# Eight dense source chunks in place of seven in a fused graph network, and count blocks begun by one-column products

## The chip, the cores and the metric

The program runs on one core of a Trainium2 chip. The metric is the device time of one execution in microseconds. The kernel before took 5922.31 us in the median of three runs (5917.29 to 5926.24). The engines are TensorE (PE; its weight loads are shown apart as PEld), VectorE (DVE), ScalarE (ACT), GpSimd (POOL) and SyncE (SP); each works through its own list of instructions and they meet at semaphores.

## What is computed

One graph convolution and four relational graph convolutions over N = 3125 nodes and E = 100000 edges, with D = 256 features and R = 4 edge types. `dst` is skewed: it is drawn as 3125 u squared. Cut to what matters:

```python
def _L0_gnn_ref(x, W, edge_index):
    src, dst = edge_index
    h = x @ W
    deg = segment_sum(ones_like(dst), dst, N)
    s = where(deg > 0, rsqrt(maximum(deg, 1)), 0.0)
    return segment_sum(h[src] * (s[src] * s[dst])[:, None], dst, N)

def _rgcn_layer(X, W, root, bias, gamma, beta, src, dst, etype, inv_deg):
    h = einsum('ni,rio->rno', X, W)                  # 4 relations
    agg = segment_sum(h[etype, src] * inv_deg[:, None], dst, N)
    out = layernorm(agg + X @ root + bias) * gamma + beta
    return elu(out) + X

x = _layernorm(x + _L0_gnn_ref(x, W0, edge_index))
y = x
for l in range(4): y = _rgcn_layer(y, W[l], root[l], bias[l], ...)
x = _layernorm(x + y)
```

## The kernel before

**Stages.** The first 890 us sort the edges by the 128-node window of their destination (NW = 25 windows), spread them over tiles of 128 edges and compute h of the first layer. Until about 1393 us the counts of the dense edges are built. Then come five message layers, q = 0 (the plain convolution) to q = 4, of about 875 us each, and between them about 30 us in which the caches of the next layer are loaded.

**Two kinds of edges.** For each set of destinations the edges whose sources lie in the K = 7 most used chunks of 128 sources are dense: they are counted once, into blocks of counts (source in chunk by relation and destination), and in each layer a block is multiplied with the chunk's rows of h, kept in SBUF (`dense_product`, L738: K * R = 28 products per window and layer, 128 x 128 times 128 x 256 in float32, which is two passes each on PE). All other edges are sparse: NT = 588 tiles, for each of which POOL gathers 128 rows of h from HBM (L586, a ring of 20 slots), DVE makes a 128 x 128 edge matrix (L1412, 12 tiles ahead), PE multiplies the two (L761, 8 slots in PSUM), and DVE adds the product to the window's sum in SBUF (L1433). DT = 318 tiles hold the dense edges; they are gone through only in the build.

**Building the counts.** 100 sets (25 windows times H = 4 groups of up to KH = 2 chunks) are counted one after the other. For each of the 318 tiles PE reads from a table whether the tile opens a new set, and runs `end_set` (one column) and `begin_set` (512 columns of zeros) for both chunks, at an address that is NOWHERE where nothing is to be done; then two products count the tile's edges (L843). `end_set` raises s_built, for which PE itself, DVE (a ring of OH = 4 pairs of one-hot matrices, L1391 and L1393) and ACT wait. ACT copies a full set from PSUM (L938, two copies), and SP stores it. Between the pairs DVE makes part of the sparse tiles' edge weights (L1379).

**A layer.** PE goes through the tiles in order; a table of steps hangs other work between them. In a window of 23 or 24 tiles the dense products are spread over the 16 tiles from the window's second on (`dense_tile`), the transposes of the window before (L684) stand at the 15th, the products for the next layer's h (L692) at the 19th to 22nd, the root products and the bias (L702, L705) early in the window after next. The first dense product of a window waits for s_dense: DVE must have added the PSUM banks of the window before (`dense_added`, L1575, four operations; L1570, one, in layer 0). dense_added stands in DVE's order behind the add of tile done_at - DA, counted from the window's end. POOL issues the gather of tile n once the tile n - 20 is done (s_mm). SP refills each chunk's block for the next window when its four products are done (s_used), 256 KB each.

Of the kernel before, what the change touches and what calls it, by code (L numbers as in the profile page):

```python
# [19 lines left out]
def build_program(nc, x, src, dst, etype, w0, weights, roots, biases, gammas, betas, out,  # L20
# [9 lines left out]
    P = 128  # L30
# [8 lines left out]
    K = 7  # L39
# [20 lines left out]
    DA = 5  # L60
# [27 lines left out]
    with ctx:  # L88
# [40 lines left out]
        d_key = sb("d_key", [P, DT])  # L129
        d_slot = sb("d_slot", [P, DT])  # L130
# [10 lines left out]
        hout = sb("hout", [P, CW, R * D])  # L141
        eps_col = sb("eps_col", [P, 1])
# [12 lines left out]
        hcaches = [hcache[:, c, :, :] for c in range(KA)] + [h_late]  # L155
        assert K <= len(hcache0) and K <= len(hcaches)
        turns = (hout[0:1, 1, D:R * D].bitcast(i32), hout[0:1, 3, D:R * D].bitcast(i32))
        TURNS = (R - 1) * D // 4
# [62 lines left out]
        def small(p, cols, dt=f32, slot=0):  # L221
# [5 lines left out]
        after_i = small(1, DT, i32)  # L227
        is_new = msg[0:1, 8:12, :].rearrange("p a b -> p (a b)")[:, 0:DT].bitcast(i32)
        turns_i = msg[0:1, 0:8, :].rearrange("p a b -> p (a b)")[:, 0:4 * DT].bitcast(i32)
        after_of, set_of, open_of, shut_of = (  # L230
            turns_i.rearrange("p (t v) -> p t v", v=4)[:, :, k] for k in range(4))
# [18 lines left out]
        size_key = sb("size_key", [P, NW])  # L250
        place = sb("place", [P, NW])
        order = sb("order", [P, NW])
        order_step = sb("order_step", [P, NW])
# [344 lines left out]
        def _(pe):  # L598
# [210 lines left out]
            def begin_set(at):  # L809
                return pe.matmul(cols(psum, at, R * P), zeros16[:, 0:P], zeros16[:, :],  # L810
                                 start=True, stop=False)

            def end_set(at):
                return pe.matmul(cols(psum, at, 1), zeros16[:, 0:P], zeros16[:, 0:1],
                                 start=False, stop=True)

            def build_counts():
                for c in range(KH):
                    begin_set(NOWHERE + c * R * P)
                    begin_set(c * R * P)  # L820
                for t in range(DT):
                    k = t % FEW
                    if k == 0:
                        turn = []
                        for u in range(t, min(DT, t + FEW), 2):
                            few = slice(4 * (u % TURNS), 4 * (u % TURNS + 2))
                            _, two = nc.values_load_multi_w_load_instructions(
                                turns[u // TURNS][0:1, few], engines=[mybir.EngineType.PE],
                                min_val=0, max_val=NOWHERE,
                                skip_runtime_bounds_check_because="a count, 0, AW or NOWHERE")  # L830
                            turn += two
                    after, at, opened, shut = turn[4 * k:4 * k + 4]
# [810 lines left out]
```

## Time and profile before

| what | us |
|---|---|
| median of three runs (range) | 5922.31 (5917.29 to 5926.24) |
| profiled execution, its own time | 5923.9 |
| its span, first to last instruction | 5922.1 |
| sorting, h of the first layer | 0 to 889 |
| building the counts | 889 to 1393 |
| layers 0 to 4, first to last tile | 872, 875, 877, 878, 872 |
| boundaries between them | about 30 each |
| mean granted clock of TensorE | 0.917 of full speed |

Busy time is the time in which an engine has an instruction of its own running. Register, branch and semaphore instructions are not counted, and the ends of matrix products are modelled. A stretch's row gives the busy time of each engine in it; a timeline's row gives an instruction's start, length, engine, line, operation, tiles and, in brackets, the idle time ahead of it with what ended it ("issue" is a wait for nothing that the profile shows).

### The profile page before, as it was taken

To read this page: it belongs to the slowest core of one execution; us is meant where nothing else is said; L and a number is where in the kernel's file an instruction comes from. 1 tells how busy PE (TensorE), PEld (TensorE's weight loads), DVE (VectorE), ACT (ScalarE), POOL (GpSimd) and SP (SyncE) were. 2 spreads that over 40 slices of the span, in tenths; PEclk is the share of its full clock that TensorE was granted. 3 is DMA by queue.
4 is the path that set the end of the run, shared out by engine and by line. 5 is a ranking of instruction groups with operands and counts; after the bars stand their busy time and mean duration, and the time that the engine had idled before them with its cause. 6 is when DMAs were issued, how large, how long until landed. Compare 5 with 4: busy or idle time off the path is not lost.

```text
span 5922.1 us, 79991 instructions
## 1 busy us (share of the span) xinstructions
PE 4783.4 (81%) x20415; PEld 3440.9 (58%) x20415; DVE 3683.8 (62%) x9969; ACT 1417.9 (24%) x3629; POOL 3269.8 (55%) x3256
## 2 busy tenths in 40 slices
PE   5878876777888887888887888887888887777776
PEld 4544432345666665666665666665666665566555
DVE  7998885565666664555554555554555555556665
ACT  1046653213555451111111111111111111011001
POOL 0058871003666664666664666665666664666664
PEclk8999997999999998999998999998899998888888
DMA  1000015312555546555555555545555555444444
GB/s 49 1 1 1 1 23 225 146 58 94 160 157 160 159 155 172 159 158 157 155 158 152 161 156 158 158 157 158 154 158 157 158 158 151 140 141 145 144 140 126
DMA packets 398886, 772.61 MB, mean 130 GB/s; under 512 B 77328, under 2 KB 166114, under 8 KB 398425
## 3 DMA queue, kind: packets, MB, share of 16 engines
q0 software_dynamic: 150720, 386.19, 24.1%
q1 hardware_dynamic: 246824, 380.53, 18.6%
q8 instruction: 162, 2.65, 0.2%
q10 hardware_dynamic: 1008, 1.84, 0.1%
q14 instruction: 172, 1.40, 0.1%
HBM read 652.04 MB, written 115.89 MB: 130 GB/s over the span
## 4 chain that ended last, share of the span: by engine, by line
PE 66%; issue 15%; DVE 10%; another core or an unknown queue 4%; ACT 2%; DVEq 1%; DMA 1%; POOL 0%; SPq 0%; ACTq 0%
PE psum L738 25%; PE psum L761 21%; PE psum L692 6%; PE psum L810 3%; PE psum L843 2%; PE psum L796 2%; DVE arena L1433 2%; DVE arena L1306 2%; PE psum L702 2%; DVE arena L1293 2%; PE psum L705 1%; DVE arena L1241 1%; PE psum L624 1%; PE psum L684 1%
## 5 line engine op out<-in xcount | busy, mean ns | idle before, releaser
L586 POOL DMA_INDIRECT msg<-h_table,g_rel x1880 | 1797.7, 956 | 1081.1 <-issue 439.7
L1433 DVE TENSOR_TENSOR arena<-arena,psum 128x256 f32 x2940 | 1224.9, 417 | 1474.7 <-PE psum L761 1093.8
L761 PE MATMUL psum<-msg,emat 128*128 128x256 f32 x4704 | 1444.1, 403 | 142.8 <-issue 76.0
L761 PEld LDWEIGHTS psum<-msg,emat 128*128 128x128 f32 x4704 | 939.7, 202 | 463.8 <-issue 286.7
L738 PE MATMUL psum<-arena,emat 128*128 128x256 f32 x3200 | 946.4, 416 | 283.6 <-issue 283.0
L1412 DVE TENSOR_SCALAR emat<-iota,node,weight 128x128 f32<-128x128 f32 x2352 | 864.3, 369 | 126.3 <-issue 40.3
L738 PEld LDWEIGHTS psum<-arena,emat 128*128 128x128 f32 x3200 | 651.6, 208 | 445.4 <-issue 350.5
L586 POOL DMA_INDIRECT msg<-h_table,g_src x472 | 457.8, 970 | 724.8 <-PE psum L761 582.8
L568 POOL DMA_INDIRECT placed_rows<-leaving,idx x300 | 440.1, 1467 | 423.5 <-issue 416.9
L586 POOL DMA_INDIRECT hout<-h_table,g_rel x472 | 451.6, 957 | 295.8 <-issue 106.3
L796 PE MATMUL psum<-arena,emat 125*128 125x453 f16 x2000 | 448.4, 358 | 86.0 <-DVE arena L1306 86.0
L1379 DVE SCALAR_TENSOR_TENSOR found<-iota,key,arena 128x512 f16<-128x512 f32 x588 | 440.9, 750 | 83.8 <-issue 30.6
L692 PE MATMUL psum<-w_sb,xt 128*128 128x512 f32 x800 | 430.6, 627 | 59.1 <-issue 50.4
L738 PE MATMUL psum<-arena,more_blocks 128*128 128x256 f32 x1600 | 430.8, 381 | 7.6 <-issue 7.2
L761 PE MATMUL psum<-hout,emat 128*128 128x256 f32 x1176 | 364.0, 404 | 32.5 <-issue 13.9
L1031 ACT ACTIVATE emat<-emat,arena 125x128 f16<-125x128 f16 x1000 | 303.0, 387 | 214.6 <-DVE emat L1285 214.6
L738 PEld LDWEIGHTS psum<-arena,more_blocks 128*128 128x128 f32 x1600 | 305.3, 191 | 54.4 <-issue 12.9
L796 PEld LDWEIGHTS psum<-arena,emat 125*128 125x128 f16 x2000 | 163.5, 98 | 261.4 <-DVE arena L1306 145.8
L738 PE MATMUL psum<-hout,more_blocks 128*128 128x256 f32 x1000 | 302.2, 409 | 2.5 <-issue 2.4
L1002 ACT ACTIVATE emat<-hout,ones 128x128 f32<-128x128 f32 x588 | 210.8, 395 | 377.8 <-PE psum L761 286.2
L761 PEld LDWEIGHTS psum<-hout,emat 128*128 128x128 f32 x1176 | 235.4, 203 | 110.3 <-issue 67.3
L912 ACT COPY hout<-psum 128x512 f32<-128x512 f32 x200 | 113.3, 583 | 671.4 <-remote 451.1
(253 smaller groups left out, 5392.3 us busy)
## 6 DMA issues: line engine op xcount, KB each, us to landing
emat<-count_blocks SPq DMA_DIRECT2D x496, 256.0 KB
more_blocks<-count_blocks SPq DMA_DIRECT2D x372, 256.0 KB
count_blocks<-emat SPq DMA_DIRECT2D x200, 256.0 KB
h_table<-hout SPq DMA_DIRECT2D x100, 512.0 KB
msg<-h_table,g_rel POOLq DMA_INDIRECT x1880
arena<-h_table SPq DMA_DIRECT2D x24, 512.0 KB
msg<-h_table,g_src POOLq DMA_INDIRECT x472
hout<-h_table,g_rel POOLq DMA_INDIRECT x472
```

Of the source, the lines that this page charges most:

```text
L568: pool.indirect_dma_start(out=placed_dram[:, :], out_offset=bass.IndirectOffsetOnAxis(ap=idx[0:EP, n:n + 1], axis=0), in_=leaving[:, n, :] ...
L586: pool.indirect_dma_start(out=slots[n % RING], out_offset=None, in_=table[:, :], in_offset=bass.IndirectOffsetOnAxis(ap=rows[:, t:t + 1], ...
L692: mm = pe.matmul(win_ps[h][:, :], xt[:, 0, k * P:(k + 1) * P], w_sb[:, k, 2 * h:2 * h + 2, :].rearrange("p r o -> p (r o)"), start=(k == 0 ...
L738: mm = pe.matmul(to, blocks[c][:, r * P:(r + 1) * P], rows, start=(c == 0 and first), stop=(c == K - 1 and last))
L761: pe.matmul(agg_ps[n % NPS], emat[:, n % BODY, :], slots[n % RING], start=True, stop=True).then_inc(s_mm, 1)
L796: pe.matmul(ps[half][:, 0:HB], slot[:, n, :], tile_hot[:, n, half * HB:(half + 1) * HB], start=False, stop=False)
L810: return pe.matmul(cols(psum, at, R * P), zeros16[:, 0:P], zeros16[:, :], start=True, stop=False)
L1002: act.activation(emat[:, t % BODY, :], square[:, i * P:(i + 1) * P], ACT.Relu, bias=ones[:, 0:1], scale=-1.0).then_inc(s_em, 1)
L1031: a = act.activation(slot[:, n, :], lane_hot[:, b, m, :], ACT.Copy, scale=val[:, bass.ds(i * SU + k, 1)])
L1379: return dve.scalar_tensor_tensor(found[:, :, :], key_v, key[:, t:t + 1], inv_v[:, :, bass.ds(w, 1), :].rearrange("p r w d -> p r (w d)"), ...
L1412: dve.tensor_scalar(emat[:, n % BODY, :], iota[:, 0:P], node[:, t:t + 1], weight[:, t:t + 1], ALU.is_equal, ALU.mult).then_inc(s_em, 1)
L1433: dve.tensor_tensor(a, a, agg_ps[n % NPS], ALU.add).then_inc(s_acc, 1)
```

## The change

K goes from 7 to 8, so NDE rises from 28000 to 32000 edges, DT from 318 to 350 and NT falls from 588 to 556 (their sum stays 906); a window has 22 or 23 sparse tiles, 32 dense products over the same 16 tiles, and 8 blocks to refill. The eighth chunk's rows of h lie in a new tile, `h_more`, and some small tables share memory to make room for it. DA goes from 5 to 4. In the build, `end_set` is gone and `begin_set` is one column wide with start and stop set; the counts themselves raise s_built, PE no longer waits for s_built, and the table has three numbers a tile in place of four, loaded once per four tiles.

```diff
-    K = 7
+    K = 8
-    DA = 5
+    DA = 4
...
+        h_more = sb("h_more", [P, R, D])
+        hcache0 = hcache0 + [h_more[:, 0, :]]
+        hcaches = [hcache[:, c, :, :] for c in range(KA)] + [h_late, h_more[:, :, :]]
...
             def begin_set(at):
-                return pe.matmul(cols(psum, at, R * P), zeros16[:, 0:P], zeros16[:, :],
-                                 start=True, stop=False)
-
-            def end_set(at):
                 return pe.matmul(cols(psum, at, 1), zeros16[:, 0:P], zeros16[:, 0:1],
-                                 start=False, stop=True)
+                                 start=True, stop=True)
...
                     if k == 0:
-                        turn = []
-                        for u in range(t, min(DT, t + FEW), 2):
-                            few = slice(4 * (u % TURNS), 4 * (u % TURNS + 2))
-                            _, two = nc.values_load_multi_w_load_instructions(
-                                turns[u // TURNS][0:1, few], engines=[mybir.EngineType.PE],
+                        few = slice(3 * (t % TURNS), 3 * (t % TURNS + min(FEW, DT - t)))
+                        _, turn = nc.values_load_multi_w_load_instructions(
+                            turns[t // TURNS][0:1, few], engines=[mybir.EngineType.PE],
...
                         pe.wait_ge(s_free, after & 127)
                         for c in range(KH):
-                            mm = end_set(shut + c * R * P if c else shut)
-                            if c == KH - 1:
-                                mm.then_inc(s_built, 1)
                             begin_set(opened + c * R * P if c else opened)
-                        pe.wait_ge(s_built, t)
                     pe.wait_ge(s_oh, t + 1)
                     for c in range(KH):
-                        pe.matmul(cols(psum, at + c * R * P if c else at, R * P),
-                                  src_hot[t % OH][:, c * P:(c + 1) * P], key_hot[t % OH],
-                                  start=False, stop=False)
+                        mm = pe.matmul(cols(psum, at + c * R * P if c else at, R * P),
+                                       src_hot[t % OH][:, c * P:(c + 1) * P], key_hot[t % OH],
+                                       start=False, stop=True, skip_group_check=True)
+                    mm.then_inc(s_built, 1)
```

PE in the build, the start of a group of four count tiles before (psum is the counts' place, emat holds the one-hot pairs, hout the table of numbers); the second count follows the last row shown:

```order
L827 TENSOR_LOAD hout x2
L834 REGISTER_ALU
L814 ISA [waits s_free]
L814 MATMUL psum<-zeros 128x1
L810 ISA
L810 MATMUL psum<-zeros 128x512
L814 ISA
L814 MATMUL psum<-zeros 128x1
L810 ISA
L810 MATMUL psum<-zeros 128x512
L843 ISA [waits s_oh,s_built]
L843 MATMUL psum<-emat 128x512
```

The same place now (the lines have moved: 812 opens, 833 counts):

```order
L822 TENSOR_LOAD hout
L828 REGISTER_ALU
L812 ISA [waits s_free]
L812 MATMUL psum<-zeros 128x1
L812 ISA
L812 MATMUL psum<-zeros 128x1
L833 ISA [waits s_oh]
L833 MATMUL psum<-emat 128x512
L833 ISA
L833 MATMUL psum<-emat 128x512
```

Both 512-column openings, both closings, one table load and the wait for s_built are gone.

PE at the start of a window's dense products in a message layer before (arena and emat hold the first chunks' h and blocks, L761 is a sparse tile; the roots L702 and the bias L705 fall between):

```order
L738 MATMUL psum<-arena,emat 128x256 [waits s_counts0,s_dense,s_hc]
L738 MATMUL psum<-arena,emat 128x256
L761 MATMUL psum<-hout,emat 128x256 [waits s_acc,s_msg16,s_em]
L738 MATMUL psum<-arena,emat 128x256 x2
L761 MATMUL psum<-hout,emat 128x256 [waits s_msg17,s_em]
L702 MATMUL psum<-root_sb,xt 128x256 [waits s_root,s_half_out]
L738 MATMUL psum<-arena,emat 128x256 [waits s_counts1]
L738 MATMUL psum<-arena,emat 128x256
L761 MATMUL psum<-hout,emat 128x256 [waits s_acc,s_msg18,s_em]
```

The same place now (L740 is the dense product, L763 the sparse tile):

```order
L740 MATMUL psum<-arena,emat 128x256 [waits s_counts0,s_dense,s_hc]
L740 MATMUL psum<-arena,emat 128x256
L763 MATMUL psum<-msg,emat 128x256 [waits s_acc,s_msg8,s_em]
L740 MATMUL psum<-arena,emat 128x256 x2
L763 MATMUL psum<-msg,emat 128x256 [waits s_msg9,s_em]
L740 MATMUL psum<-arena,emat 128x256 [waits s_counts1]
L740 MATMUL psum<-arena,emat 128x256
L763 MATMUL psum<-msg,emat 128x256 [waits s_acc,s_msg10,s_em]
```

Two products stand ahead of every tile, where it was one or two (28 over 16 tiles).

PE at the end of a window's dense products before (the transposes L684 wait for s_xn, the seventh chunk's h lies in hout):

```order
L738 MATMUL psum<-hout,more_blocks 128x256 [waits s_counts6]
L761 MATMUL psum<-msg,emat 128x256 [waits s_msg9,s_em]
L684 MATMUL psum<-ident,hout 128x128 [waits s_ev,s_xn]
L684 MATMUL psum<-ident,hout 128x128
L738 MATMUL psum<-hout,more_blocks 128x256 x2
L761 MATMUL psum<-msg,emat 128x256 [waits s_acc,s_msg10,s_em]
L738 MATMUL psum<-hout,more_blocks 128x256
L761 MATMUL psum<-msg,emat 128x256 [waits s_msg11,s_em]
```

The same place now:

```order
L763 MATMUL psum<-msg,emat 128x256 [waits s_msg1,s_em]
L686 MATMUL psum<-ident,hout 128x128 [waits s_ev,s_xn]
L686 MATMUL psum<-ident,hout 128x128
L740 MATMUL psum<-h_more,more_blocks 128x256 [waits s_counts7]
L740 MATMUL psum<-h_more,more_blocks 128x256
L763 MATMUL psum<-msg,emat 128x256 [waits s_acc,s_msg2,s_em]
L740 MATMUL psum<-h_more,more_blocks 128x256 x2
L763 MATMUL psum<-msg,emat 128x256 [waits s_msg3,s_em]
```

The transposes keep their place, the last four products are the eighth chunk's, and the stretch ends ahead of the same tile of the window.

## Rows read from the trace of the kernel before

**Rows 1.** The page's busy times: us (share of the span) xinstructions.

```profile
PE 4783.4 (81%) x20415; PEld 3440.9 (58%) x20415; DVE 3683.8 (62%) x9969; ACT 1417.9 (24%) x3629; POOL 3269.8 (55%) x3256
```

**Rows 2.** Stretches: length, then busy PE, PEld, DVE, ACT, POOL; clock, DMA share, GB/s.

```profile
923.00:1055.00 132.00, 96.50 (x467) 46.38 (x468) 69.74 (x242) 50.77 (x95) 1.90 (x2) 0.90 0.51 193
1055.00:1393.00 338.00, 263.22 (x1422) 136.71 (x1420) 208.62 (x731) 53.37 (x100) 0.00 (x0) 0.97 0.21 78
...
2274.00:2306.00 32.00, 15.11 (x33) 6.93 (x31) 13.47 (x43) 4.55 (x10) 3.77 (x4) 0.74 0.19 66
...
3210.00:4087.00 877.00, 744.77 (x2943) 578.05 (x2943) 494.81 (x1446) 131.88 (x213) 558.42 (x584) 0.93 0.53 160
...
5022.00:5894.00 872.00, 666.12 (x2573) 524.34 (x2574) 517.10 (x1562) 85.73 (x120) 560.20 (x585) 0.87 0.48 143
```

**Rows 3.** Timeline of PE in the build, late part: start, length, instruction, idle before.

```profile
1194.64 0.17 PE L814 MATMUL psum<-zeros 128*128 128x1 f16 x1 [1.72 <-issue]
...
1195.73 0.17 PE L814 MATMUL psum<-zeros 128*128 128x1 f16 x1
...
1200.53 0.17 PE L814 MATMUL psum<-zeros 128*128 128x1 f16 x1 [1.56 <-issue]
...
1206.53 0.17 PE L814 MATMUL psum<-zeros 128*128 128x1 f16 x1 [1.76 <-issue]
```

**Rows 4.** Groups of instructions from 1055 to 1393: busy, mean ns, idle before.

```profile
L843 PE MATMUL psum<-emat 128*128 128x512 f16 x474 | 147.9, 394 | 0.0
L1379 DVE SCALAR_TENSOR_TENSOR found<-iota,key,arena 128x512 f16<-128x512 f32 x132 | 98.6, 747 | 19.6 <-issue 19.6
...
L938 ACT COPY emat<-psum 128x512 f32<-128x512 f32 x100 | 53.7, 589 | 285.6 <-PE psum L814 284.6 <-DMA count_blocks<-emat 1.0
```

**Rows 5.** Timeline of PE in layer 2, from one window's last dense product on.

```profile
3597.35 0.59 PE L738 MATMUL psum<-hout,more_blocks 128*128 128x256 f32 x2
3597.78 1.46 PE L761 MATMUL psum<-msg,emat 128*128 128x256 f32 x6
...
3608.85 1.10 PE L738 MATMUL psum<-arena,emat 128*128 128x256 f32 x4 [3.60 <-issue]
```

**Rows 6.** Timeline of DVE in the same stretch.

```profile
3598.27 0.42 DVE L1433 TENSOR_TENSOR arena<-arena,psum 128x256 f32 x1 [2.42 <-PE psum L761]
...
3598.99 0.41 DVE L1433 TENSOR_TENSOR arena<-arena,psum 128x256 f32 x1
...
3606.34 0.48 DVE L1575 SCALAR_TENSOR_TENSOR arena<-psum,inv,arena 128x256 f32 x1 [0.28 <-issue]
...
3607.63 1.11 DVE L1575 SCALAR_TENSOR_TENSOR arena<-psum,inv,arena 128x256 f32 x2 [0.15 <-issue]
```

**Rows 7.** Timeline of PE in layer 4, one window's dense stretch and the next start.

```profile
5111.54 1.25 PE L738 MATMUL psum<-arena,emat 128*128 128x256 f32 x4
...
5130.18 0.59 PE L761 MATMUL psum<-msg,emat 128*128 128x256 f32 x2
...
5142.12 1.50 PE L738 MATMUL psum<-arena,emat 128*128 128x256 f32 x4 [3.06 <-issue]
```

**Rows 8.** Timeline of POOL in layer 2: gathers.

```profile
3571.71 0.94 POOL L586 DMA_INDIRECT msg<-h_table,g_rel  x1 [1.84 <-PE psum L761]
3572.96 0.95 POOL L586 DMA_INDIRECT msg<-h_table,g_rel  x1 [0.31 <-issue]
...
3586.42 0.95 POOL L586 DMA_INDIRECT msg<-h_table,g_rel  x1 [1.99 <-PE psum L761]
...
3598.33 0.94 POOL L586 DMA_INDIRECT msg<-h_table,g_rel  x1 [1.91 <-PE psum L761]
```

**Rows 9.** What waited for what from 3300 to 4000: us, times, longest.

```profile
PE psum L738 <- issue: 53.7, 22, 4.4
...
PE psum L684 <- DVE hout L1523: 26.7, 10, 4.4
```

**Rows 10.** DMA issues of the page: the cache loads.

```profile
arena<-h_table SPq DMA_DIRECT2D x24, 512.0 KB
```

More of the change, by code:

```diff
@@ L128, in build_program @@
         zeros16 = sb("zeros16", [P, R * P], f16)
-        d_key = sb("d_key", [P, DT])
-        d_slot = sb("d_slot", [P, DT])
         end_i = sb("end_i", [1, ND], i32)
@@ L141, in build_program @@
         hout = sb("hout", [P, CW, R * D])
+        d_key, d_slot = (hout[:, 0, D + k * DT:D + (k + 1) * DT] for k in range(2))
+        assert D + 2 * DT <= R * D
         eps_col = sb("eps_col", [P, 1])
@@ L225, in small @@
             return a if dt is f32 else a.bitcast(dt)
-        after_i = small(1, DT, i32)
+        after_i = small(1, DT, i32, slot=4)
         is_new = msg[0:1, 8:12, :].rearrange("p a b -> p (a b)")[:, 0:DT].bitcast(i32)
-        turns_i = msg[0:1, 0:8, :].rearrange("p a b -> p (a b)")[:, 0:4 * DT].bitcast(i32)
-        after_of, set_of, open_of, shut_of = (
-            turns_i.rearrange("p (t v) -> p t v", v=4)[:, :, k] for k in range(4))
+        turns_i = msg[0:1, 0:8, :].rearrange("p a b -> p (a b)")[:, 0:3 * DT].bitcast(i32)
+        after_of, set_of, open_of = (
+            turns_i.rearrange("p (t v) -> p t v", v=3)[:, :, k] for k in range(3))
         before16 = small(EP, EP // 2 + 1, f16)[:, 0:EP]
@@ L249, in build_program @@
         d_pick = small(ND, ND, slot=4)
-        size_key = sb("size_key", [P, NW])
-        place = sb("place", [P, NW])
+        size_key = small(P, NW, slot=1)
+        place = small(P, NW, slot=1)
         order = sb("order", [P, NW])
-        order_step = sb("order_step", [P, NW])
+        order_step = small(P, NW, slot=1)
         leaving = sb("leaving", [EP, 2 * SS, 2])
@@ L823, in build_counts @@
                     if k == 0:
-                        turn = []
-                        for u in range(t, min(DT, t + FEW), 2):
-                            few = slice(4 * (u % TURNS), 4 * (u % TURNS + 2))
-                            _, two = nc.values_load_multi_w_load_instructions(
-                                turns[u // TURNS][0:1, few], engines=[mybir.EngineType.PE],
[L829 to L832, printed above, removed]
+                        few = slice(3 * (t % TURNS), 3 * (t % TURNS + min(FEW, DT - t)))
+                        _, turn = nc.values_load_multi_w_load_instructions(
+                            turns[t // TURNS][0:1, few], engines=[mybir.EngineType.PE],
+                            min_val=0, max_val=NOWHERE,
+                            skip_runtime_bounds_check_because="a count, 0, AW or NOWHERE")
+                    after, at, opened = turn[3 * k:3 * k + 3]
                     if t:
@@ L1358, in _ @@
                                            ALU.is_equal, ALU.mult))
-                    done(dve.tensor_tensor(d_slot[:, :], d_slot[:, :], part, ALU.add))
+                    done(dve.tensor_tensor(d_slot, d_slot, part, ALU.add))
             dve.sem_inc(s_decoded, 1)
```

20 lines of the change are left out of this document (5 added, 15 removed).

## The prediction

> **What bounds the kernel now.** I read the busy shares first. TensorE (PE) leads with 81%, then VectorE (DVE) 62%, GpSimd (POOL) 55% [rows 1]. A share is a mean over stages, so I read the stretches next [rows 2]. The change touches two: the building of the count blocks (923 to 1393 us, PE busy 73 to 78%) and the five message layers, about 875 us each and 4.4 ms together. The decisive thing there is to compare layer 2 with layer 4. Layer 4 has no window products and no transposes: PE is busy 666 us in place of 745, yet the layer takes 872 us in place of 877. So PE's work as such is not what a layer's length follows. POOL's busy time is the same in both (558 and 560 us).
>
> Then the timelines of one window. In layer 2 the last dense product starts at 3597.35, the next window's first one at 3608.85 after 3.60 us of idle time [rows 5]; DVE's dense_added runs from 3606.34 to 3608.74 [rows 6]. So PE restarts 0.1 us after DVE has emptied the PSUM banks: a closed loop of dense stretch, wait for DVE, dense_added, next stretch. In layer 4 it closes in the same way: stretch from 5111.54 to 5130.18 (18.6 us), restart at 5142.12, so 11.9 us of waiting [rows 7]. Why does DVE come so late? Its adds arrive in bunches: it idles 2.42 us to 3598.27 for PE, then takes add after add every 0.72 us [rows 6]. POOL resumes at 3571.71, 3586.42 and 3598.33 after 1.84 to 1.99 us of waiting for the same tiles, and otherwise issues a gather every 1.25 us with 0.3 us between them [rows 8]; the third resumption, at 3598.33, is the one at which DVE's bunch starts. PE's completions thus seem to become visible mostly when POOL stops for them, late by up to the distance of two such stops. That is my reading, inferred from three stops; it is not settled.
>
> **Part 1, the build.** Before, each of 318 count tiles has on PE two one-column closings, two 512-column openings and two 512-column counts, and a wait for the closing (s_built) ahead of the counts. Four tiles take 1.0 us each (1194.64 to 1195.73 the first) and then PE idles 1.56 to 1.76 us at the register loads: 5.9 to 6.0 us per four, 1.48 us each [rows 3]. Over 1055 to 1393 there are 474 counts, so 237 tiles in 338 us, 1.43 us each [rows 2, 4]. After, a tile has two one-column openings and two counts, one register load in place of two per four tiles, no wait for its own closing, and there are 350 tiles.
>
> Each 512-column pass costs about 0.22 us of the array, so a tile loses 0.44 us of passes and keeps 0.56 to 0.71 us (between the passes alone and 1.0 us times 5 of 7 sequencer rows). With a load gap of 0.8 us (half) to 1.76 us (whole) per four, PE needs 0.76 to 1.15 us a tile. DVE gives a floor: busy 208.6 us for 237 tiles, 0.88 us each [rows 2], of which the early edge weights are 132 at 0.75 us [rows 4]. I take 1.0 us, nearer to DVE's floor, since both engines then run tightly coupled. Some 260 of the 350 tiles lie in the part where sets are large: 260 us in place of 338, a gain of 78; at 0.93 us a tile 96, at 1.15 us 39. In the first 132 us sets hold one or two tiles and ScalarE's flush (two copies of 589 ns a set, [rows 4]) and its stores rule; there s_built now comes with the count itself and not one tile later, so a flush starts sooner. I take 12 us there, between 0 and 30. **Build: -90 us, between -39 and -126.** If I am wrong on PE, DVE is late next, then the flush.
>
> **Part 2, the layers.** Per window 4 dense products are added and 1.28 tiles dropped. A product is two passes of 0.215 us (3597.35 to 3597.78, [rows 5]): 4 cost 1.72 us, 215 us over 125 windows. The dropped tiles are 160 in all. Each drops a gather (1.25 us of POOL), two passes (0.43 us of PE) and about 0.72 us of DVE. Nothing in the trace shows a tile's worth alone, so I bound it: nothing (if the loop holds no dropped tile), or the whole pace of 877 / 588 = 1.49 us, 238 us in all. The 16 tile positions of the dense stretch are the same before and after, so the 4 products lie on the loop: +1.72 us. Against that stand three gains.
>
> First, dense_added stands after the 18th tile of a short and the 19th of a long window in both kernels (DA is lowered with the window's length); long windows fall from 13 of 25 to 6 of 25, 0.28 of a tile or 0.41 us. Second, the lateness. In layer 2 POOL is busy 558.4 us and spends 584 x 0.30 = 175 us between gathers; the remaining 144 us at about 1.63 us a stop (1.84 to 1.99 less 0.30) are 88 stops, one per 10.0 us. With 556 gathers POOL needs 698 us; in a layer of 865 us 167 us are left, 102 stops, one per 8.5 us. Half a distance is 0.75 us, and a bunch is then 5.5 and not 6.7 tiles, 1.2 x 0.72 = 0.86 us less to catch up: together -1.6 us. Third, PE waits 26.7 us at the transposes (L684) in 700 us or 20 windows [rows 9], 1.3 us a window; by the same lateness, 15% less is 0.2 us. Sum: 1.72 - 0.41 - 1.6 - 0.2 = -0.49 us a window, **about -60 us over 125 windows**, from a range of -238 to +215. PE, busy 745 of 877 us, would then be busy about 774 of 865: there is room, but little, so I don't go further towards the whole pace.
>
> **Part 3, small things.** The cache load at four layer boundaries grows by 512 KB (24 such loads before, [rows 10]; a boundary is 32 us, [rows 2]); at most 3 us each, I take 2: **+8 us**. The refill grows from 7 to 8 blocks a window on SP, and all of them are asked for a window ahead: nothing, or with that cover gone a wait at the eighth chunk's first product. The 3 dropped DVE operations on one partition and one more pass of the loops over chunks cancel within a microsecond or two.
>
> **Sum.** 5923.9 (span 5922.1 and 1.8 around it) - 90 - 60 + 8 = 5782 us; the median of the runs is 1.6 us below the profiled one, so 5780 us.
>
> **Rivals.**
> *The loop keeps its wait* (slower). If the wait from the last dense product to the next window's first (11.5 us in layer 2, 11.9 in layer 4) doesn't shrink, the products lengthen each window by 1.72 us and the dropped tiles, which lie in the wait, buy 0.41 us at most: +164 to +215 us. With the build and the boundaries: 5998 to 6047. For it: the loop is closed to 0.1 us in both windows shown. Against it: layer 4's shorter stretch was made up by a longer wait, so the wait is elastic. It ends slower once the layers grow by over 0.75 us a window.
> *PE's idle time stays* (slower). PE's own work grows by 100 products less 32 tiles a layer, 68 x 0.43 = 29 us, 147 us in all; if its 132 idle us a layer are latency and stay, 5924 + 147 - 90 + 8 = 5989. Against it: layer 4 has 79 us less of PE work and is 5 us shorter.
> *The tiles set the pace.* Then the layers follow the number of tiles: -238 us, 5604. For it: layers with unequal PE work and equal gathers take equal time. Against it: PE would have to be busy 774 of 829 us while it waits at the dense gate 53.7 us in 700 [rows 9].
> *DVE sets the pace.* A tile takes 0.72 us off DVE, 160 tiles 115 us: 5727. Against it: DVE is busy 495 of 877 us. The Trainium skill ("Perfetto Trace Analysis", Identifying the Most-Contended Engine) says that matmul busy time tells little of TensorE's headroom and that weight-load busy time should be taken instead; that is 58% here and puts DVE's 62% first [rows 1]. By that rule the dropped tiles are the gain and the added products are nearly free, which is this rival; the rows of DVE's idle time speak against it.
> *The build doesn't do what it says*: DVE or the flush holds it where it was, with 350 tiles in place of 318. Gain 0 to 39 us, so 5830 to 5872.
>
> **How the numbers follow.** Chances: forecast 0.55 (layers -130 to +10), tiles' pace 0.15, DVE's 0.04, build without gain 0.06, PE's idle time stays 0.14, loop keeps its wait 0.06. The last two end slower: 0.20. About 0.05 lies within 0.2% (12 us, about what a measurement of this kernel can tell from no change), where a part of the gain in the build is lost in the layers. The rest, 0.75, is faster. The range from 5640 to 6000 leaves out the loop that keeps its wait and half of the tiles' pace, some 0.14.
>
> **What would show it.** In the profile after: the counting of dense edges (first to last count) some 90 us shorter, at about 1.0 us a tile, DVE with less idle time there; layers of about 862 us, POOL stopping more often and each bunch of DVE shorter; PE's dense stretch longer by 1.7 us and the wait behind it shorter by more. Wrong would be a layer above 880 us (the loop keeps its wait) or below 840 (tiles' pace), a build above 420 us, or waits at the eighth chunk.

## The result, and the profile after

The changed kernel takes 5585.17 us in the median (5580.81 to 5589.18) against 5920.6 us of the kernel before on the same chip: a ratio of 0.9435 with a 95% interval of 0.9424 to 0.9445, 335 us less. I had forecast 5780 us and a range from 5640; the sign is right, the gain is 2.4 times the forecast and the time lies below the range.

Two stages hold all of it (first to last count of the build; first to last add of a layer; the rest between the layers):

| us | before | after | difference | forecast |
|---|---|---|---|---|
| build of the counts | 502.1 | 360.9 | -141 | -90 |
| layers 0 to 4 together | 4388.4 | 4193.3 | -195 | -60 |
| four boundaries together | 108.3 | 109.5 | +1 | +8 |

The busy times of the page of the changed kernel answer to [rows 1]:

```profile
PE 4689.2 (84%) x20583; PEld 3457.0 (62%) x20583; DVE 3572.3 (64%) x9682; ACT 1402.0 (25%) x3565; POOL 3115.6 (56%) x3096
```

Its stretches answer to [rows 2], in the same columns: the early build, the late build, a boundary, layer 2 and layer 4.

```profile
923.00:1055.00 132.00, 96.64 (x477) 44.78 (x475) 97.90 (x355) 64.10 (x120) 3.69 (x4) 0.78 0.66 244
1055.00:1251.00 196.00, 152.41 (x904) 86.09 (x904) 181.57 (x678) 38.38 (x73) 0.00 (x0) 0.99 0.26 100
2097.00:2127.00 30.00, 14.72 (x34) 6.68 (x32) 11.64 (x37) 4.55 (x10) 3.79 (x4) 0.71 0.22 69
2993.00:3835.00 842.00, 751.58 (x3081) 587.12 (x3082) 475.46 (x1383) 132.46 (x213) 527.76 (x553) 0.96 0.56 170
4731.00:5561.00 830.00, 666.82 (x2710) 551.65 (x2711) 500.24 (x1502) 85.72 (x120) 528.94 (x553) 0.87 0.51 154
```

In the late build DVE is busy 182 of 196 us: it is now the bound there, at 0.87 us a count tile (452 counts are 226 tiles; 0.80 us of each DVE is busy). Layer 2 is 35 us shorter than in [rows 2] with 7 us more of PE's busy time in it; 842 us for 556 tiles are 1.51 us a tile, 877 for 588 were 1.49. PE in the build (to compare with [rows 3]) has no wide openings, and 0.64 us of idle time ahead of a group of four:

```profile
1150.06 0.31 PE L812 MATMUL psum<-zeros 128*128 128x1 f16 x2 [0.64 <-issue]
1150.31 0.60 PE L833 MATMUL psum<-emat 128*128 128x512 f16 x2
1150.75 0.20 PE L812 MATMUL psum<-zeros 128*128 128x1 f16 x2
```

PE around two windows' ends in layer 2 (to [rows 5]; L740 is a dense product, L763 a sparse tile):

```profile
3304.87 1.18 PE L763 MATMUL psum<-msg,emat 128*128 128x256 f32 x4
...
3310.92 1.66 PE L740 MATMUL psum<-arena,emat 128*128 128x256 f32 x4 [4.87 <-issue]
...
3334.29 1.03 PE L740 MATMUL psum<-h_more,more_blocks 128*128 128x256 f32 x4
...
3343.33 1.10 PE L740 MATMUL psum<-arena,emat 128*128 128x256 f32 x4 [1.56 <-issue]
```

From one first product to the next are 32.4 us; the stretch is 24.4 us of them, to the end of its last product, and 8.0 lie behind it. What waited for what from 3100 to 3700 us, 600 us or 18 windows (us, times, longest; to [rows 9]):

```profile
DVE arena L1416 <- PE psum L763: 144.2, 79, 4.3
...
PE psum L740 <- issue: 34.7, 15, 4.9
...
PE psum L686 <- DVE hout L1506: 7.8, 4, 3.4
```

The transposes' wait has gone from 1.3 to 0.4 us a window. Over the windows of layers 1 to 3 (but each layer's first) the stretch went from 24.4 to 24.0 us on average and the wait behind it from 10.2 to 8.9; in layer 4 the stretch grew from 21.7 to 22.7 and the wait fell from 12.7 to 9.9. In layers 1 to 4 the loop is still closed to 0.3 us in 83% of the windows or more.

### The profile page after: what moved, and what is told of

The parts are those of the page before. It is cut to its first block, busy times and chain, and to the rows that moved or that the text cites. A ratio compares the mean times of both kernels' runs of the same rounds, so it can differ in the third digit from the quotient of the medians.

```text
span 5587.7 us, 79070 instructions
## 1 busy us (share of the span) xinstructions
PE 4689.2 (84%) x20583; PEld 3457.0 (62%) x20583; DVE 3572.3 (64%) x9682; ACT 1402.0 (25%) x3565; POOL 3115.6 (56%) x3096
## 4 chain that ended last, share of the span: by engine, by line
PE 64%; issue 13%; DVE 12%; another core or an unknown queue 3%; ACT 2%; DMA 2%; DVEq 1%; POOL 0%; SPq 0%; ACTq 0%
PE psum L740 30%; PE psum L763 20%; PE psum L694 6%; PE psum L798 2%; DVE arena L1227 2%; DVE arena L1289 2%; DVE arena L1276 2%; PE psum L704 1%; DVE arena L1416 1%; DVE found L1362 1%; PE psum L707 1%; PE psum L626 1%; DMA count_blocks<-emat 1%; DVE emat L1376 1%
## 5 line engine op out<-in xcount | busy, mean ns | idle before, releaser
L588 POOL DMA_INDIRECT msg<-h_table,g_rel x1776 | 1696.8, 955 | 1061.7 <-issue 413.8
L1416 DVE TENSOR_TENSOR arena<-arena,psum 128x256 f32 x2780 | 1158.3, 417 | 1318.6 <-PE psum L763 999.5
L763 PE MATMUL psum<-msg,emat 128*128 128x256 f32 x4448 | 1336.0, 394 | 87.9 <-issue 27.3
L740 PE MATMUL psum<-arena,emat 128*128 128x256 f32 x3200 | 915.1, 411 | 265.3 <-issue 265.1
L763 PEld LDWEIGHTS psum<-msg,emat 128*128 128x128 f32 x4448 | 871.1, 198 | 357.5 <-issue 223.1
L740 PEld LDWEIGHTS psum<-arena,emat 128*128 128x128 f32 x3200 | 645.8, 206 | 425.3 <-issue 332.0
L1395 DVE TENSOR_SCALAR emat<-iota,node,weight 128x128 f32<-128x128 f32 x2224 | 825.0, 373 | 121.1 <-issue 40.2
L588 POOL DMA_INDIRECT msg<-h_table,g_src x448 | 434.6, 970 | 582.0 <-PE psum L763 461.6
L1362 DVE SCALAR_TENSOR_TENSOR found<-iota,key,arena 128x512 f16<-128x512 f32 x556 | 417.5, 751 | 83.6 <-issue 34.8
L740 PE MATMUL psum<-arena,more_blocks 128*128 128x256 f32 x1600 | 412.0, 380 | 1.3 <-issue 1.1
L763 PE MATMUL psum<-hout,emat 128*128 128x256 f32 x1112 | 338.5, 396 | 19.0 <-DMA hout<-h_table,g_rel 10.0
L740 PEld LDWEIGHTS psum<-arena,more_blocks 128*128 128x128 f32 x1600 | 304.6, 191 | 45.1 <-issue 3.3
L763 PEld LDWEIGHTS psum<-hout,emat 128*128 128x128 f32 x1112 | 218.6, 198 | 89.8 <-issue 56.2
L740 PE MATMUL psum<-h_more,more_blocks 128*128 128x256 f32 x1000 | 264.8, 389 | 0.1
```

Source lines behind the costliest of these rows:

```text
L588: pool.indirect_dma_start(out=slots[n % RING], out_offset=None, in_=table[:, :], in_offset=bass.IndirectOffsetOnAxis(ap=rows[:, t:t + 1], ...
L740: mm = pe.matmul(to, blocks[c][:, r * P:(r + 1) * P], rows, start=(c == 0 and first), stop=(c == K - 1 and last))
L763: pe.matmul(agg_ps[n % NPS], emat[:, n % BODY, :], slots[n % RING], start=True, stop=True).then_inc(s_mm, 1)
L1362: return dve.scalar_tensor_tensor(found[:, :, :], key_v, key[:, t:t + 1], inv_v[:, :, bass.ds(w, 1), :].rearrange("p r w d -> p r (w d)"), ...
L1395: dve.tensor_scalar(emat[:, n % BODY, :], iota[:, 0:P], node[:, t:t + 1], weight[:, t:t + 1], ALU.is_equal, ALU.mult).then_inc(s_em, 1)
L1416: dve.tensor_tensor(a, a, agg_ps[n % NPS], ALU.add).then_inc(s_acc, 1)
```

## Experiments on the layers

The kernel before takes 5861 to 5865 us on the chips on which these ran, so I compare each time by its ratio to the kernel before, and stages with stages of runs on these chips. There the layers 1 to 4 of the kernel before, left as they are in e1, take 3457 us together, and those of the changed kernel, left as they are in e2, e7, e8, e12 and e15 to e17, 3298 to 3315 us.

**Which half brings what (e1, e2).** The two halves of the change apart:

```diff
-    K = 8
+    K = 7
-    DA = 4
+    DA = 5
```

> The changed kernel with seven chunks again (K = 7, DA = 5, 588 sparse tiles, 318 count tiles): the new way of building the counts alone. If the build is held by VectorE's 0.87 us a tile plus the slower start, as in the changed kernel (361 us for 350 tiles), 318 tiles take about 330 us in place of 502: 5750 us, and the five layers keep their 872 to 878 us. If part of the build's gain came with the eighth chunk, it is nearer to my forecast for the build, 5920 - 90 = 5830 us.

The ratio is 0.9742 (0.9725 to 0.9758): 5707.9 against 5860.6, 153 us. The build takes 356 us; 330 were expected. The expectation took off 32 tiles at 0.87 us. But only some 20 of them stand behind the 50th set, and the 51st is copied from 1029 us on, no sooner than in the changed kernel (1024). Late in the build DVE is the bound here too, at 0.90 us a tile (839 rows of PE are 210 tiles):

```profile
1055.00:1243.00 188.00, 143.19 (x839) 79.61 (x839) 176.71 (x654) 39.63 (x74) 0.00 (x0) 0.98 0.29 107
```

e2 is the changed kernel with `begin_set`, `end_set`, the loads and the wait of the old `build_counts`.

> Eight chunks with the old build (512-column openings, closings, two loads, the wait for the closing). The build at 1.43 to 1.58 us a tile takes about 550 us (350 tiles for 318), 48 us more than before. If the layers' gain is theirs alone they take 830 to 842 us as in the changed kernel, 193 us less in all: 5920 + 48 - 193 = 5775 us. If the layers gained from something the new build left behind, they are back at 860 or more and the time is above 5850 us.

Its ratio is 0.9759 (0.9743 to 0.9775), 144 us; the build takes 543.5 us and the five layers 4121 against 4317 in e1, 196 less. So each half gains by itself. The layers' gain is the same with either build; the build's gain is about 150 us at 318 count tiles (e1) and 183 at 350 (543.5 to 361), so the two single gains, 153 and 144 us, add up to less than the whole change brings.

**The price of a product and of a tile (e3, e4).** e3 has the changed kernel's tiles with the old number of products:

```diff
...
-                    for i in range(K * R):
+                    for i in range((K - 1) * R):
                         put(work, dense_tile(j, i), lambda j=j, i=i: dense_product(q, j, i))
```

> The changed kernel without the dense products of the eighth chunk (left out of the computation): 556 sparse tiles, 28 products a window over the same 16 tiles; the eighth block is still refilled. Theory A, the tiles set the pace and the products are free: 5585 us, layers 830 to 842. Theory B, the closed loop of dense stretch and dense_added with a wait of fixed length: 4 x 0.43 = 1.72 us less in each of 125 windows, 5370 us. Theory C, my forecast's elastic wait: half or less of that, 5480 to 5585 us.

e4 has the old tiles with the new number of products:

```diff
...
-                    for i in range(K * R):
+                    for i in range((K + 1) * R):
                         put(work, dense_tile(j, i), lambda j=j, i=i: dense_product(q, j, i))
```

> The kernel before with the last chunk's four products made twice (so the sums are not the reference's): 588 sparse tiles, 32 products a window over the same 16 tiles. Theory A: 5920 us, layers 872 to 878. Theory B: 1.72 us more in each of 125 windows, 6135 us. Theory C: in between, 5960 to 6060 us.

The ratios are 0.9390 (0.9375 to 0.9406) and 1.0042 (1.0025 to 1.0059). Layers 1 to 4 together, us:

| | 28 products a window | 32 products | price of 400 products |
|---|---|---|---|
| 588 tiles a layer | 3457 (e1) | 3476 (e4) | +19 |
| 556 tiles a layer | 3290 (e3) | 3298 (e2) | +8 |
| price of 128 tiles | 167 | 178 | |

A product costs 0.02 to 0.05 us, not the 0.43 us for which it holds PE; a tile costs 1.30 to 1.39 us. Layer 2 of e4 (3194 to 4065) and of e1 (3038 to 3902), in the columns of [rows 2]; first e4:

```profile
3194.00:4065.00 871.00, 775.07 (x3150) 605.76 (x3150) 501.96 (x1456) 132.20 (x213) 553.82 (x581) 0.95 0.53 159
```

and e1:

```profile
3038.00:3902.00 864.00, 742.30 (x2950) 573.88 (x2950) 499.34 (x1455) 132.31 (x213) 553.72 (x582) 0.94 0.55 160
```

33 us more of PE's work fit into 7 us more of time. Theory B, the closed loop with a fixed wait, asked for +172 us in four layers, and falls.

**Does the place in the loop matter? (e11)**

```diff
-    DA = 4
+    DA = 2
```

> The changed kernel with DA = 2: dense_added stands two tiles later in VectorE's order (behind the 20th and 21st tile). If the closed loop of dense stretch and dense_added sets the pace, each window grows by two tiles' pace or by the two adds and edge matrices ahead of it, 1.4 to 2.9 us, 125 windows: 175 to 360 us. If the gathers set it (A1), the wait merely moves and the time stays within 30 us.

The ratio is 0.9486 (0.9464 to 0.9509), and layers 1 to 4 take 3342 us, 27 to 44 us above the unchanged ones: 0.3 to 0.4 us a window for two tiles' delay. A loop that is closed in most windows is not what sets the pace; its wait gives way.

**What in a tile costs 1.3 us? (e5, e6, e10, e9)** e5 gathers 64 rows, e6 and e10 add a memset to GpSimd behind each gather, e9 leaves every second gather out:

```diff
+                    some = P if n < RING else P // 2
...
-                        out=slots[n % RING], out_offset=None, in_=table[:, :],
-                        in_offset=bass.IndirectOffsetOnAxis(ap=rows[:, t:t + 1], axis=0)
+                        out=slots[n % RING][0:some, :], out_offset=None, in_=table[:, :],
+                        in_offset=bass.IndirectOffsetOnAxis(ap=rows[0:some, t:t + 1], axis=0)
```

> The changed kernel with 64 of the 128 rows gathered per tile from the second round of the ring on (half of the rows are left out, the other half of a slot stays stale): same tiles, products and adds, only GpSimd's work per gather and the gathered bytes change. Theory A1, GpSimd's gathers set the layers' pace (1.26 us each plus the stops): the pitch falls well below 1.26 us and the layers shrink until PE holds them, to about 780 us each, 250 to 300 us in all. Theory A2, a tile's price lies with PE, DVE and the closed loop, and the gathers are hidden: less than 50 us in all. If the pitch stays at 1.26 us the run tells nothing.

```diff
                     ).then_inc(s_msg[n % RING], 16)
+                    if n:
+                        pool.wait_ge(s_tick, n)
+                    pool.memset(tick[:, :], 0.0).then_inc(s_tick, 1)
```

> The changed kernel with one tiny memset (one element) on GpSimd behind each gather, some 0.1 to 0.4 us of GpSimd's time a tile and no DMA. Theory A1: each tile costs that much more, 2780 x 0.2 = 560 us more, between 280 and 1100. Theory A2: the 90 stops a layer (1.3 us each above the usual 0.3) take it up, so little or nothing until 0.2 us a tile are used up.

Neither moved the gathers' pitch as meant, so neither decides between A1 and A2. In e5 GpSimd's row for a gather is 0.90 us in place of 0.95 although half of the rows are gone, and in e6 the memset (0.09 us) fits into the 0.3 us that stand between two gathers anyway. The ratios are 0.9415 (0.9399 to 0.9431) and 0.9446 (0.9430 to 0.9462), layers 1 to 4 take 3305 and 3313 us. One thing e5 does show: half of the gathered bytes buys nothing. And the rows don't come too late: in layer 2 PE waits 0.6 us in all for gathered rows in the changed kernel, 0.9 us in e1.

e10 uses 128 x 256 elements for the memset, in layers 1 to 4:

> The changed kernel with a memset of 128 x 256 on GpSimd behind each gather of layers 1 to 4 (its time is not yet seen here; the pitch of the gathers will tell). Theory A1: each layer grows by 556 times what the pitch grows above 1.26 us. Theory A2: the first 0.2 us a tile (90 stops of 1.3 us above the usual gap, 117 us a layer) cost nothing.

GpSimd in layer 2 of e10:

```profile
3501.24 0.33 POOL L596 MEMSET zeros<- 128x256 f16 x1
3501.74 0.95 POOL L589 DMA_INDIRECT msg<-h_table,g_rel  x1 [0.17 <-issue]
```

A gather every 1.45 us now, and only 4 to 14 stops above 0.6 us in a layer, where the changed kernel has 87 to 96. The ratio is 0.9421 (0.9405 to 0.9436), layers 1 to 4 take 3299 us: nothing. A1, by which GpSimd's own time sets the pace, falls: 0.2 us more a gather cost nothing.

In e9 PE's wait for a slot counts only the gathers that are left:

```diff
+        def skipped(n):
+            return n >= NT and n % NT >= RING and n % 2 == 1
...
+                    if skipped(n):
+                        continue
                     pool.indirect_dma_start(
...
-                    pe.wait_ge(s_msg[n % RING], (n // RING + 1) * 16)
+                    pe.wait_ge(s_msg[n % RING], 16 * sum(not skipped(m) for m in range(n % RING, n + 1, RING)))
```

> The changed kernel with every second gather of layers 1 to 4 left out from the 21st tile on (the slot keeps its old rows): same tiles, products, edge matrices and adds; GpSimd issues half as many gathers. Theory A1, gathers and their stops set the layers' pace: with 290 gathers GpSimd needs 365 us a layer, PE's 750 busy us become the bound, layers 1 to 4 fall from 827 to 780 us or less (layer 0 stays). Theory A2, a tile's price lies with PE, DVE and the closed loop: layers 1 to 4 stay within 10 us of 827. Theory A3, completions reach VectorE late only while GpSimd issues: the wait behind the dense stretch falls from 9 us to 5 or less, and the same 780 us or less follow.

The ratio is 0.8743 (0.8728 to 0.8758); layers 1 to 4 take 2892 us, more than 400 us less than with all gathers. PE in layer 2 of e9 from one stretch to the next (L745 dense products, L768 sparse tiles), and the layer as a stretch:

```profile
3223.89 1.03 PE L745 MATMUL psum<-h_more,more_blocks 128*128 128x256 f32 x4
...
3231.21 1.03 PE L745 MATMUL psum<-arena,emat 128*128 128x256 f32 x4
```

```profile
2875.00:3607.00 732.00, 720.19 (x3086) 579.92 (x3086) 475.62 (x1391) 132.79 (x213) 266.48 (x281) 0.99 0.47 145
```

No idle time stands ahead of the stretch, and PE is busy 720 of 732 us: this layer is PE's own work but for 12 us, with the same products, tiles and adds. The mean time from the end of a tile's product to the start of its add (all tiles of layers 1 to 4) is 2.1 us here, 5.2 in the changed kernel and 5.9 in the kernel before. VectorE's own queue is part of that; of the adds alone ahead of which VectorE idled more than 0.3 us, the product that they waited for had ended 0.4 us before on average here, 4.2 in the changed kernel.

**As many gathers as the change drops, and no tile (e13).** The kernel before with every 17th gather left out:

```diff
+        def skipped(n):
+            return n >= NT and n % NT >= RING and n % NT % 17 == 0
...
+                    if skipped(n):
+                        continue
                     pool.indirect_dma_start(
```

> The kernel before with every 17th gather of layers 1 to 4 left out (33 of 588; the slot keeps its old rows), all tiles, products, edge matrices and adds kept. Theory G, a dropped tile's price is its gather's: layers 1 to 4 each lose about what they lost by the change, 33 x 1.2 to 1.5 = 40 to 50 us of 865. Theory T, the price is the tile's work on PE and DVE and half the gathers merely took GpSimd far from its limit: less than 15 us a layer.

The ratio is 0.9738 (0.9722 to 0.9754). Layers 1 to 4 take 3305 us against 3457 in e1: 152 us for 132 gathers, 1.15 us each, and about what the changed kernel's layers take there with 128 tiles fewer. Layer 2:

```profile
3154.00:3983.00 829.00, 723.23 (x2950) 562.21 (x2950) 497.94 (x1455) 132.18 (x213) 523.83 (x548) 0.96 0.54 162
```

So most of the price of a dropped tile, 1.15 of 1.30 to 1.39 us, is its gather's; the product, the edge matrix and the add that go with it are worth the small rest.

**The gathers, or a busy GpSimd? (e14)** e9 with two memsets of 128 x 512 in the place of each gather left out:

> Half of the gathers of layers 1 to 4 as in the run with half gathers, but GpSimd runs two memsets of 128 x 512 in the place of each one left out, so that it is about as busy as with all gathers. If it is the gathers (their issue or their transfers) that make PE's completions late, layers 1 to 3 stay at 730 us. If it is GpSimd being busy, they go back towards 827 us.

```profile
2879.00:3607.00 728.00, 719.53 (x3086) 579.88 (x3086) 483.42 (x1390) 132.81 (x213) 555.29 (x817) 0.99 0.49 146
```

GpSimd is busy 555 us, as in e1, and the layer stays at 728 us; the ratio is 0.8706 (0.8692 to 0.8721). It is the gathers themselves that keep PE's completions from VectorE, not GpSimd being at work.

The traces' records of semaphore updates show where the time is lost. Products end at least 0.43 us apart, but in layers 1 to 4 of the changed kernel 627 of the 1939 recorded updates of s_mm come less than 0.15 us behind the one before; in e9 6 of 2052, in e14 2 of 1885. Of the products before the idle 4.87 us shown above, the last ends at 3306.05; five updates then come between 3309.72 and 3310.00, and GpSimd, which had stopped at 3308.09, goes on at 3309.98. Half of the adds ahead of which VectorE idled start within 0.14 us of an update. So the update itself comes late and in bunches, and VectorE answers it at once.

## Experiments on the build

All are the changed kernel with a part of the old build put back; the layers stay.

**One at a time (e7, e8, e15).**

```diff
-                return pe.matmul(cols(psum, at, 1), zeros16[:, 0:P], zeros16[:, 0:1],
+                return pe.matmul(cols(psum, at, R * P), zeros16[:, 0:P], zeros16[:, :],
```

> The changed kernel with openings of 512 columns in place of one, all else as it is: 0.44 us more of PE a count tile. If VectorE holds the build at 0.87 us a tile and PE needs 0.6, PE then needs about 1.05 us and the build grows by 350 x 0.18 = 60 us to about 420 us. If the passes were what the old build's 1.43 us consisted of, it goes back most of the way, to 500 us. The layers stay.

The build takes 377 us, 16 more (ratio 0.9459, 0.9444 to 0.9475). Wide openings alone are not what the old build consisted of: most of their time was free beside VectorE's 0.87 us, and PE is now almost full:

```profile
1055.00:1268.00 213.00, 205.09 (x936) 91.36 (x935) 190.62 (x700) 40.87 (x77) 0.00 (x0) 1.00 0.26 97
```

```diff
+                        pe.wait_ge(s_built, t)
                     pe.wait_ge(s_oh, t + 1)
```

> The changed kernel with the wait of PE for its own last count (s_built) put back ahead of each tile's counts: PE drains once a tile. If draining was the larger part of the old 1.43 us a tile, the build grows by 100 us or more; by my prediction's reading (passes 0.44, loads 0.2) it costs 0 to 40 us. The layers stay.

461 us, 100 more (ratio 0.9590, 0.9574 to 0.9606). But draining is not all of that. The late build of e8, with the granted clock in the third column from the right:

```profile
1055.00:1349.00 294.00, 243.58 (x954) 108.90 (x953) 202.69 (x713) 42.98 (x81) 0.00 (x0) 0.61 0.20 74
```

The clock is 0.61, near the lower of TensorE's two levels, and two counts take 1.03 us in place of 0.60:

```profile
1150.58 0.24 PE L812 MATMUL psum<-zeros 128*128 128x1 f16 x2
1150.93 1.03 PE L834 MATMUL psum<-emat 128*128 128x512 f16 x2
1152.50 0.31 PE L812 MATMUL psum<-zeros 128*128 128x1 f16 x2 [0.54 <-issue]
```

e15 raises s_built at the next tile's opening:

```diff
+                            mm = begin_set(opened + c * R * P if c else opened)
+                        mm.then_inc(s_built, 1)
...
-                    mm.then_inc(s_built, 1)
+                mm.then_inc(s_built, 1)
```

> The changed kernel with s_built raised by the next tile's opening, as in the old build, and not by the count itself: VectorE's ring of one-hot pairs and ScalarE's flush learn of a count one tile later; the narrow opening, the single load and the missing wait stay. If the early signal was a good part of the build's gain: 30 to 60 us more than 361 us. If draining (100 us) and the wide passes (54 us behind it) were all that mattered: less than 10 us.

374 us, 13 more (ratio 0.9453, 0.9437 to 0.9469): neither of the two answers, nearer to the second.

**Together (e12, e16, e17).** e12 has e7's and e8's edit:

> The changed kernel with both the wait for PE's own last count and the 512-column openings put back. With the wait PE is the build's bound (461 us, 100 above), so the two wide passes, 0.43 us a tile, now show: 350 x 0.43 = 150 us more, though not above the 543 us of the whole old build with eight chunks; so 530 to 545 us. If VectorE's share still hides the passes: 475 us.

415 us, 46 us *less* than with the wait alone (ratio 0.9533, 0.9517 to 0.9548). The late build:

```profile
1055.00:1302.00 247.00, 207.24 (x917) 88.51 (x916) 191.63 (x684) 39.73 (x74) 0.00 (x0) 1.00 0.21 80
```

With the wide products PE's clock stays at full speed, and the wait then costs 415 - 377 = 38 us. e12 has all of e8's work and more, and what changed in its favour is the clock; so I put at least 46 of e8's 100 us down to the clock. No run has e8's work at the full clock.

To e12, e16 adds the second register load, and e17 the late signal as well:

```diff
-                        few = slice(3 * (t % TURNS), 3 * (t % TURNS + min(FEW, DT - t)))
+                        for v in range(t, min(DT, t + FEW), 2):
+                            few = slice(3 * (v % TURNS), 3 * (v % TURNS + min(2, DT - v)))
```

> The wait and the 512-column openings put back as in e12, and the numbers of four count tiles loaded in two loads of six in place of one of twelve. Late part of the build: 1.09 us a tile in e12, 1.42 in the whole old build (e2). If the second load is most of the rest, 0.1 to 0.25 us a tile more: 25 to 60 us, the build at 440 to 475 us. If it hides behind the counts: 415 us.

> e16 and s_built raised by the opening, one tile late, as in the old build; all of it is then old but the one-column closings. If the closings cost little, the build comes to 530 to 543 us, that of e2. If the closings (two products and two of seven sequencer rows a tile) carry most of what e16 leaves open, it stays within 20 us of e16.

652 and 798 us, far outside both answers and above the old build's 543 (ratios 0.9896, 0.9880 to 0.9913, and 1.0170, 1.0153 to 1.0187). These are no clean step back to the old build: ahead of a group of four PE idles 3.3 us in e16 where the old build had 1.6 to 1.8 and e12 1.2 (first e12, then e16):

```profile
1152.98 0.60 PE L812 MATMUL psum<-zeros 128*128 128x512 f16 x2 [1.18 <-issue]
```

```profile
1199.58 1.03 PE L812 MATMUL psum<-zeros 128*128 128x512 f16 x2 [3.32 <-issue]
```

In e17, besides, PE waits for the wide opening itself, where the old build waited for a closing that stands ahead of the last opening. Two loads of six numbers cost more than the old two of eight, and the clock falls again (0.84 over the late build of e16, 0.80 in e17). The load itself is seen among PE's sequencer rows. Late build, the changed kernel (ns, least, median, longest), one load of twelve for four tiles:

```profile
L822 PEldq TENSOR_LOAD <-hout x57: 833/849/1581, 1054.1 to 1248.3; - x57
```

and the kernel before, two loads of eight for the same four tiles:

```profile
L827 PEldq TENSOR_LOAD <-hout x117: 587/590/1267, 1058.7 to 1388.5; - x117
```

and e16, two loads of six:

```profile
L824 PEldq TENSOR_LOAD <-hout x136: 813/1470/2652, 1053.8 to 1539.9; - x136
```

What can be said: the loads stand in PE's way at 0.85 us for four tiles now and at twice 0.59 to 1.27 before; the wait and the wide openings are worth 54 us together; the remaining 128 us to the old build lie between e12 and e2, which differ in the loads, the closings and the late signal; their shares stay open.

## Why the prediction missed

*The stages.* The comparison of layer 4 with layer 2 in [rows 2] pointed the right way: equal gathers, unequal PE work, equal time. e3 and e4 confirm it: 400 products are worth 8 to 19 us of some 3400.

*The failing step in the layers* is the sum "1.72 - 0.41 - 1.6 - 0.2 = -0.49 us a window". The layers lost 195 / 125 = 1.56 us a window. Its first term was wrong: I put the four products on the loop at their full 1.72 us since the loop is closed ([rows 5 to 7]), and they cost 0.08 to 0.19 us a window (e2 to e4). The three gains were too large, and that hid part of the miss. By the price of a tile they come to 1.28 x 1.30 to 1.39 = 1.66 to 1.78 us together, and I had 0.41 + 1.6 + 0.2 = 2.2; with these gains and the right price of the products the sum would have been -2.0 to -2.1 us, some -260 us. The third term names the right effect, an elastic wait that follows the gathers, but its size came from the stops, which didn't do what I expected; the second was too large, as two tiles' delay costs 0.3 to 0.4 us (e11), so 0.28 of a tile some 0.05 (an estimate); the fourth was too small, 0.9 us and not 0.2. I also let PE's lack of room hold me back: I counted 29 us more of PE's busy time a layer, and in layer 2 it is 7, at a granted clock of 0.96 in place of 0.93, while PE's idle time fell from 132 to 90 us. The rival "the tiles set the pace" came nearest, with -238 us and a chance of 0.15. Its mechanism, as written, was the number of tiles; by e13 and e9 it is the number of gathers.

*The argument for the third term* was partly wrong. I expected GpSimd to stop more often (102 stops a layer); it stops 87 to 96 times (83 to 91 before). And e10, with hardly a stop left, is as fast, though its 556 gathers at 1.45 us fill 806 of some 825 us and leave little to gain. So the number of stops doesn't set the time; what I had inferred from three stops, that completions become visible mostly when GpSimd stops, fits the bunched updates. That completions are late because of gathers is shown by e9 and e14; how a gather holds an update back is not.

*The failing step in the build* is "I take 1.0 us" with "I take 12 us there". The floor that I had read from VectorE, 0.88 us a tile, is what the late build runs at (0.87), and the early part gained 31 us (the 51st set is copied from 1024 us on in place of 1055). Of the 51 us that I missed, 19 are thus early and 32 late. That the floor fits so well is in part luck: it was DVE's busy time, and that itself fell to 0.80 us a tile. Being "nearer to the floor" was no reason to stay above it, once PE needs less than the floor. My splitting of PE's cost was wrong as well: I laid it to the passes (0.44 us) and half a load gap; the passes are worth 16 us by themselves and 350 x 0.44 = 154 only if PE were the bound, which it isn't. I also read the old tile as 1.0 us of PE where [rows 3] give 1.08 without the gap; that made my figure smaller and not larger.

*The rest.* The boundaries cost 1 us and not 8; the eighth chunk's products idle 0.1 us in all, so its refill never shows as a wait. Of the two rivals that end slower, e4 and e11 rule out the loop that keeps its wait, and e4 the idle time that stays. (The 5998 to 6047 us given for the first of them leave out the 8 us of the boundaries; with these the sum is 6006 to 6057 for the profiled execution. Nothing hangs on it.) VectorE's pace, the rival to which the Trainium skill's rule led ("Perfetto Trace Analysis", Identifying the Most-Contended Engine), is ruled out for the layers by e13, which leaves VectorE's work as it is; by weight-load busy time DVE still leads after the change (64% against 62%), and in the late build, at 182 of 196 us, it indeed is the bound.

## What to carry to other kernels

A loop that closes in most windows need not be the bound: vary its parts, and see whether the wait in it gives way. Where an engine waits for completions that another engine's list seems to hold back, count the operations of each kind per unit of time in two stages with unequal work; the kind whose count follows the time is the suspect, and one run that removes only it (e13) is worth more than any sum. Where one engine needs less than the floor of another that it runs coupled with, that floor was the better forecast here (0.87 us a tile, and 0.90 in e1, for 0.88), not a value above it; it holds only for the part of the stage that the tiles set.

## What the runs showed of the hardware that was not expected

Indirect gathers of GpSimd delay TensorE's completions on their way to VectorE: from the end of a product to its add are 2.1 us on average with half of the gathers and 5.2 (the changed kernel) or 5.9 (e1) with all, at equal GpSimd busy time (e14 against e1: 555 and 554 us in layer 2) and little changed by half the rows in each (5.1 us in e5). The semaphore's updates themselves come bunched: a third of those recorded less than 0.15 us behind the one before (changed kernel), and next to none in e9 and e14. A gather's row on GpSimd hardly depends on its rows (0.95 us for 128, 0.90 for 64). TensorE's clock was granted 0.61 in a build with one-column openings and a drain per tile, and 1.00 in the same build with 512-column openings, and with more work it took 46 us less. And a register load of six numbers took 1.47 us in the median (e16), longer than one of twelve (0.85) or of eight (0.59); why is not shown.
